# Early scratch and load order ahead of the attention stage, and the last pair of each propagation stage in two halves

### What does this kernel compute?

```python
edge_index = jnp.stack([src, dst])
x = _layernorm(x + _L0_gnn_ref(x, src, dst, edge_weight, W, b, gamma, beta))   # GCN, batch norm, relu
x = _layernorm(x + _L1_gnn_ref(x, ..., src, dst, edge_type_86))                # relational attention
x = _layernorm(x + _L2_gnn_ref(x, edge_index, edge_weight))                    # three propagation steps
x = _layernorm(x + _L3_gnn_ref(x, edge_index, edge_weight1, attr3, attr5, W3)) # tensor product

# L1, by edge: s = h[src], y = h[dst]
msg = einsum("eb,ebo->eo", w_comp[etype], einsum("ei,bio->ebo", s, weight))
a = tanh(relu(sum((s @ A1.T + b1) * (y @ A2.T + b2 + rel_emb[etype]), -1) / sqrt(32)))
h_new = relu(segment_sum(a * msg, dst) + h[src[last_edge]] @ self_loop)        # 0 without an edge

# L2
out = y
for _ in range(3):
    agg = segment_sum(norm[:, None] * out[row], col)
    out = clip(0.9 * agg + 0.1 * y, 0, 1)
```

### What does the change do?

The two early dense steps take their scratch from `planes` (the tile P) instead of `wide`. The types of pair 0 are loaded ahead of B's stores. ScalarE copies the first dense step's turned rows ahead of B's last `root`, and makes the one-hot form of pair 0's types ahead of the dense steps. TensorE turns both halves of pair 0 through the first pair of banks, and waits for the last dense step only after pair 0's attention matmuls; GpSimd waits for the early dense stores ahead of O1. In O1, O2 and O3 the last pair's gathers count on two semaphores, and VectorE works off the pair in two halves. Left out of the diff are the lines that only put `scratch(k)[0]`, `[1]` or `[2]` for `dxt`, `dq` or `do_`.

```diff
-        dxt, dq, do_ = (wide[:, k * DW:(k + 1) * DW] for k in range(3))
+        dense_late = tuple(wide[:, k * DW:(k + 1) * DW] for k in range(3))
+        dense_early = tuple(planes[:, k * DW:(k + 1) * DW] for k in range(3))
+        def scratch(k):
+            return dense_early if isinstance(k, int) and k < EARLY else dense_late
...
+        half_in = {"O1": gathered["D"][0], "O2": gathered["D"][1], "O3": gathered["T"][0]}
+        HALF_IN = GATHER * ROUNDS + 16 * TILES
...
-            rounds(sp, b_round)
...
             dense_load(0)
+            sp.wait_ge(gram_done, 1)
+            load_types(0)
+            rounds(sp, b_round)
             for k in dense_alone("R"):
                 dense_load(k + 1)
                 dense_store(k)
-            sp.wait_ge(d_out, 16 * EARLY)
-            load_types(0)
...
+            pool.wait_ge(d_out, 16 * EARLY)
             for name, prev, table in (("O1", "R", tab_r), ("O2", "O1", tab_o1), ("O3", "O2", tab_o2)):
                 for q in range(2):
                     pool.wait_ge(tabled[prev][q], 16 * PAIRS // 2)
-                for c in range(PAIRS):
+                for c in range(PAIRS - 1):
                     landed(name, c)
                     gather(name, table, i_safe, c, lambda t: P[:, c, t, :])
+                c = PAIRS - 1
+                landed(name, c)
+                for h, arrived in enumerate((half_in[name], gathered[name][c % RING])):
+                    for t in range(TILES * h, TILES * (h + 1)):
+                        nc.gpsimd.indirect_dma_start(
+                            P[:, c, t, :], None, table, bass.IndirectOffsetOnAxis(ap=i_safe[:, c, t:t + 1], axis=0),
+                            bounds_check=None, oob_is_err=False).then_inc(arrived, 16)
...
+                    if last(c + 1):
+                        dense_turned(0)
                     root("B", c)
-            rounds(act, b_round)
...
+            def dense_middle(k):
                 hold(act, d_v1, k + 1)
                 nc.scalar.activation(dstd[:, :], dvar[:, :], ACT.Sqrt, bias=eps[:, 1:2], scale=(1.0 + EPS) / D).then_inc(d_s1, 1)
                 hold(act, d_x2, k + 1)
-                nc.scalar.activation(dq, da, ACT.Relu, scale=1.0 - ALPHA).then_inc(d_relu, 1)
+                nc.scalar.activation(scratch(k)[1], da, ACT.Relu, scale=1.0 - ALPHA).then_inc(d_relu, 1)
                 if not final(k) and not (isinstance(k, int) and k == EARLY - 1):
                     dense_turned(k + 1)
+            def dense_again(k):
                 hold(act, d_c2, k + 1)
...
-            dense_turned(0)
-            for k in dense_alone("R"):
-                dense_square1(k)
-                dense(k)
-            act.wait_ge(d_out, 16 * EARLY)
+            def dense(k):
+                dense_middle(k)
+                dense_again(k)
+            rounds(act, b_round)
+            def take_q(c, j, h):
+                hold(act, q_set, 2 * c + h + 1)
+                for b, lo, hi in ((bank[2], 0, 4), (bank[3], 4, TILES)):
+                    q = b[:, 0:(hi - lo) * QW].rearrange("p (t w) -> p t w", w=QW)
+                    copy(cur[:, j, TILES * h + lo:TILES * h + hi], q[:, :, 0:D])
+                    op = copy(qs[:, TILES * h + lo:TILES * h + hi], q[:, :, D:])
+                op.then_inc(q_out, 1)
...
+                    take_q(c, j, h)
...
+            def first_rows(h):
+                a, b = turns[0]
+                act.wait_ge(turned["R"], h + 1)
+                copy(fx[0:2 * D, h, 0:512], a[0:2 * D, :])
+                copy(fx[0:2 * D, h, 512:CHUNK], b[0:2 * D, 0:CHUNK - 512]).then_inc(fx_set["R"], 1)
             one_hot(0)
-            fetch_r(0, 0)
+            for k in range(2):
+                dense_square1(k)
+                dense(k)
+            for h in range(2):
+                first_rows(h)
+            take_q(0, 0, 0)
+            take_q(0, 0, 1)
             squash(0)
...
+                def last_in_halves(name=name):
+                    c = PAIRS - 1
+                    for h in range(2):
+                        tt, e, n = slice(TILES * h, TILES * (h + 1)), slice(BLOCK * h, BLOCK * (h + 1)), BLOCKS * h
+                        if h == 0:
+                            dve.wait_ge(half_in[name], HALF_IN)
+                        else:
+                            dve.wait_ge(gathered[name][c % RING], GATHER * (ROUNDS - 1) + 16 * TILES)
+                        v.tensor_tensor(msg[:, tt], P[:, c, tt], over(norm2[:, c, tt]), ALU.mult)
+                        settle()
+                        v.transpose(fm[:, e], flat(msg)[:, e])
+                        settle()
+                        v.tensor_tensor_scan(fs[:, e], two(cont, c)[:, e], fm[:, e], 0.0, ALU.mult, ALU.add)
+                        settle()
+                        for q in range(BLOCKS):
+                            v.tensor_copy(blk[:, n + q:n + q + 1], fs[32 * q:32 * q + 32, BLOCK * (h + 1) - 1:BLOCK * (h + 1)])
+                        settle()
+                        here = 2 * BLOCKS * c + n
+                        v.tensor_tensor_scan(run[:, n + 1:n + 1 + BLOCKS], through[:, here:here + BLOCKS], blk[:, n:n + BLOCKS], run[:, n:n + 1],
+                                             ALU.mult, ALU.add)
+                        settle()
+                        for q in range(BLOCKS):
+                            v.tensor_copy(carry[32 * q:32 * q + 32, h:h + 1], run[:, n + q:n + q + 1])
+                        settle()
+                        v.scalar_tensor_tensor(fo[:, e], two(pref, c)[:, e], carry[:, h:h + 1], fs[:, e], ALU.mult, ALU.add)
+                        settle()
+                        v.transpose(flat(msg)[:, e], fo[:, e])
+                        settle()
+                        v.scalar_tensor_tensor(msg[:, tt], Z[:, c, tt, DST:], 1.0 - ALPHA, agg[:, tt], ALU.mult, ALU.add)
+                        settle()
+                        if name != "O3":
+                            op = v.tensor_scalar(P[:, c, tt], msg[:, tt], 0.0, 1.0, ALU.max, ALU.min)
+                            if h:
+                                op.then_inc(stored[name], 1)
+                            settle()
+                            continue
+                        v.tensor_scalar(msg[:, tt], msg[:, tt], 0.0, 1.0, ALU.max, ALU.min)
+                        settle()
+                        v.tensor_tensor(y[:, tt], Z[:, c, tt, DST:], msg[:, tt], ALU.add)
+                        settle()
+                        v.tensor_reduce(ysum[:, tt], y[:, tt], AX.X, ALU.add)
+                        settle()
+                        v.scalar_tensor_tensor(yc[:, tt], over(ysum[:, tt]), 1.0 / D, y[:, tt], ALU.mult, ALU.subtract).then_inc(centered[name], 1)
+                        dve.wait_ge(squared[name], 2 * c + h + 1)
+                        op = v.tensor_reduce(yvar[:, tt], yq[:, tt], AX.X, ALU.add)
+                        if h:
+                            op.then_inc(var_set[name], 1)
+                    if name == "O3":
+                        dve.wait_ge(std_set[name], c + 1)
+                        v.reciprocal(yr[:, 0:PT], ystd[:, 0:PT])
+                        settle()
+                        v.scalar_tensor_tensor(Z[:, c, :, DST:], yc[:, 0:PT], -1.0, over(yr[:, 0:PT]), ALU.mult, ALU.mult).then_inc(stored[name], 1)
+                        settle()
                 def o_round(r, name=name):
                     for j in range(RING):
                         c = RING * r + j
+                        if last(c + 1):
+                            last_in_halves()
+                            return
...
-            def turn(name, rows, h, k):
+            def turn(name, rows, h, k, to=None):
                 for t in range(TILES):
-                    b = turns[h][t // 4]
+                    b = turns[h if to is None else to][t // 4]
                     op = t_.transpose(b[0:k, 128 * (t % 4):128 * (t % 4) + 128], rows[:, TILES * h + t, 0:k], idn[:, :])
...
+                if isinstance(k, int) and k == 0:
+                    pe.wait_ge(bn_used, 2 * PAIRS)
...
-            pe.wait_ge(d_set, EARLY)
...
+            pe.wait_ge(gathered["R"][0], GATHER)
+            pe.wait_ge(d_xt, EARLY)
             for h in range(2):
-                turn_r(0, 0, 0, h)
+                hold(pe, fx_set["R"], h)
+                turn("R", chunk(Z, 0, SRC), h, 2 * D, 0)
+            pe.wait_ge(d_y, EARLY)
             for h in range(2):
                 for t in range(TILES):
                     attend(0, h, t)
+            pe.wait_ge(d_set, EARLY)
```

More of the change, by code:

```diff
@@ L398, in dense_store @@
                 hold(sp, d_set, k + 1)
-                sp.dma_start(dense_rows(out, k), do_).then_inc(d_out, 16)
+                sp.dma_start(dense_rows(out, k), scratch(k)[2]).then_inc(d_out, 16)
             def dense_load(k):
@@ L656, in b_round @@
                         fetch_b(c + 2)
+                    if last(c + 1):
+                        dense_turned(0)
                     root("B", c)
```

(26 more changed lines are left out.)

### What did one profiled run look like?

One profiled execution on the slowest core, in us unless ns is written; L12 is line 12 of the kernel. 1 busy time (PEld: TensorE's weight loads), 2 busy tenths in 40 slices (PEclk: granted clock), 3 DMA queues, 4 the chain that ended last, 5 costly groups with the idle time before them and its releaser, 6 DMA issues. The chain is left out here.

```text
span 2680.7 us, 22213 instructions
## 1 busy us (share of the span) xinstructions
PE 958.8 (36%) x5713; PEld 685.5 (26%) x5713; DVE 1713.5 (64%) x3686; ACT 455.5 (17%) x929; POOL 1855.3 (69%) x1976
## 2 busy tenths in 40 slices
PE   0350000011138488888733333333022023532331
PEld 0350000011138355555422222222011012321121
DVE  3300000177758669999878887888788848876752
ACT  0120000000006233434212212111122102111100
POOL 6777777777742457777457776777677757777776
PEclk9995555555558678888855555555555566666665
DMA  5981000011101211111122222222222211111100
GB/s 110 203 277 20 2 2 2 7 15 14 15 6 31 50 51 34 41 50 37 24 52 62 63 64 61 66 61 56 41 52 53 40 17 23 19 19 19 19 12 11
DMA packets 216507, 120.68 MB, mean 45 GB/s; under 512 B 165684, under 2 KB 196002, under 8 KB 216417
## 3 DMA queue, kind: packets, MB, share of 16 engines
q1 hardware_dynamic: 154209, 95.91, 13.4%
q0 software_dynamic: 56448, 23.80, 6.1%
q10 hardware_dynamic: 5760, 0.02, 0.1%
HBM read 70.36 MB, written 52.04 MB: 46 GB/s over the span
## 5 line engine op out<-in xcount | busy, mean ns | idle before, releaser
L461 POOL DMA_INDIRECT P<-tab_o,i_safe x392 | 388.0, 990 | 146.6 <-issue 123.9
L461 POOL DMA_INDIRECT Z<-tab_b,i_ptr x196 | 200.0, 1020 | 143.4 <-DMA tab_b<-Z 78.1
L461 POOL DMA_INDIRECT Z<-tab_o,i_ptr x196 | 191.6, 978 | 76.6 <-issue 76.6
L461 POOL DMA_INDIRECT P<-tab_r,i_safe x196 | 191.5, 977 | 69.9 <-issue 61.1
L571 POOL DMA_INDIRECT out<-P,i_out x196 | 195.3, 996 | 59.7 <-issue 59.7
L1439 PE MATMUL banks<-wide 128*32 128x33 f32 x784 | 45.6, 244 | 532.3 <-DVE wide L1068 532.3
L461 POOL DMA_INDIRECT Z<-aug,i_src x196 | 190.4, 972 | 63.2 <-issue 61.2
L461 POOL DMA_INDIRECT Z<-x,i_dst x196 | 187.2, 955 | 67.8 <-issue 61.5
L487 POOL DMA_INDIRECT aug<-trow,i_aug x196 | 190.4, 971 | 61.2 <-issue 61.2
L1043 DVE TENSOR_TENSOR sw<-dinv,Z 128x14 f32<-128x14 f32 x14 | 2.8, 201 | 353.9 <-DMA Z<-aug,i_src 353.9
L1216 DVE TENSOR_REDUCE msg<-wide 128x64 f32<-128x1024 f32 (+1 forms) x196 | 191.5, 977 | 2.0
(11 more groups left out here) (286 smaller groups left out, 3050.0 us busy)
## 6 DMA issues: line engine op xcount, KB each, us to landing
aug<-wide SPq DMA_DIRECT2D x31, 450.0 KB
dx<-x SPq DMA_DIRECT2D x40, 320.0 KB, 3.1
out<-wide SPq DMA_DIRECT2D x40, 320.0 KB, 2.4
wide<-x SPq DMA_DIRECT2D x31, 400.0 KB
wide<-etype SPq DMA_DIRECT2D x13, 896.0 KB, 5.1
tab_o<-P SPq DMA_DIRECT2D x28, 224.0 KB, 2.1
P<-tab_o,i_safe POOLq DMA_INDIRECT x392, 2.4
tab_o<-Z SPq DMA_DIRECT2D x28, 224.0 KB, 3.3
```

The lines of the kernel that those rows point to most:

```text
L461: nc.gpsimd.indirect_dma_start(to(t), None, table, bass.IndirectOffsetOnAxis(ap=index[:, c, t:t + 1], axis=0), bounds_check=limit, oob_is_ ...
```

### How long did it take before?

| | |
|---|---|
| time, median of 3 runs | 2680.12 us (2678.27 to 2684.85) |
| the profiled execution's own time | 2682.57 us |
| its span | 2680.7 us |
| busy, share of the span: GpSimd (POOL) | 69% |
| VectorE (DVE) | 64% |
| TensorE (PE) | 36% |
| ScalarE (ACT) | 17% |

### What did the forecast say?

The prediction took VectorE, busy 362 of 402 us, to bound the attention stage, its start set by the border ahead. 2680.1 - 20 (border) - 2 (halves) = 2658 us, range 2652 to 2667 us.

### What happened to the run time?

Run time stayed within half a per cent, down by 0.45%.

The time went from 2682.70 to 2667.83 us (medians of five runs each; ratio 0.9955, 95% interval 0.9943 to 0.9966): 14.9 us less by the medians (9 to 15 us by the interval), where 22 were predicted, and just outside the range of 2652 to 2667 us. The profiled execution after took 2666.99 us, its span is 2665.1 us.

A forecast was written before the change was run, and what follows sets the result against it.

The forecast's parts named there:

- all of the border's gain reaches the end: Attention stage: VectorE, busy 362 of 402 us, sets the pace, so all 20 us won ahead of it reach the end.
- The argument that four pairs are gathered ahead: Attention stage: GpSimd has four pairs gathered ahead, offered in support of the full 20 us reaching the end.
- The strongest way to the other side: Attention stage absorbs the early start as VectorE waits for GpSimd, and halves cost extra: about 2688 us; slower by over 0.3%: 0.02.
- the extra cost that it named for the halves: Within the rival: extra VectorE work of the halves costs some 2.7 us at each of three borders.
- The border itself: Ahead of attention: dense steps end near 922, turnings and copies about 926, VectorE's first product about 941, not 961.09: 20 us.
- the 15.4 us from matmul to product: Start of attention: time from first attention matmul to VectorE's first product, 15.4 us, taken as unchanged.
- The halves: Last pairs of propagation stages: half a pair 4.9 us, first half held by busy VectorE; 0.5 us gain, 2 us in all.

### Why was the prediction right in direction and wrong on what reaches the end?

- **The main cause.** In the attention stage GpSimd's scaling and centring of the rows meet VectorE's tail of a pair (the scan, copies and sums behind its products) by pair 3 instead of from pair 9 on, and that gave back 15.7 of the 24.5 us that the change had won ahead of the stage. VectorE's head start was 24.5 us and GpSimd's only 11.6 us, since GpSimd's gathers still start when the table of the stage before has landed. GpSimd's round there, centring included, was 28.9 us before and 29.5 after; VectorE's pair takes 27.5 when nothing holds it. VectorE therefore came up with GpSimd early, and pairs 3 to 11 took 29.7 us on average. From the start of pair 0 to that of pair 13 the stage grew from 364.2 to 379.9 us; VectorE's new waits for TensorE's products are 12.1 us, and its own instructions grew by 4.2. With GpSimd's centring left out of the changed kernel the same 13 pairs took 361.3 us, and the time was 0.9871 of before's instead of 0.9955.
- **The step that failed** is that, with VectorE setting the stage's pace, all of the border's gain reaches the end: of 24.5 us at pair 0, 8.9 were left at pair 13. VectorE was busy for 362 of 402 us, but that share was taken from a kernel in which it had started late enough to stay clear of GpSimd for nine pairs. The argument that four pairs are gathered ahead looked at the rows only, and not at the round of the engine that also centres. The strongest way to the other side that was named, the stage absorbing the early start because GpSimd becomes what VectorE waits for, is what happened to most of it, in another form: VectorE shows no wait on GpSimd, and the extra cost that it named for the halves did not come. That the time still came near the range is in part luck: the border gave 24.8 us instead of 20, and from pair 13 to the end the lead grew by 6.7 us, where 2 were predicted for the halves.
- **How GpSimd holds VectorE without a wait.** Its operations run beside VectorE's tail of a pair. In the changed kernel it is mostly small copies that grow there, 16.5 us in all instead of 12.8: one that takes 0.16 us alone took 0.89 beside a GpSimd multiplication and ended at 1162.19 + 0.89 = 1163.08, the multiplication at 1163.06. With TensorE's idle time filled the collisions were heavier, and instructions with two operands in SBUF grew too: one that takes 0.62 us took 1.30 beside a GpSimd operation of 0.94 us. The products read from PSUM kept their 0.69 us throughout. The Trainium skill's page "SBUF — State Buffer", section "Who interferes with whom", says that VectorE and GpSimd share one pair of ports under an exclusive lock, which VectorE takes for a copy in a mode that uses both ports, and needs for a second operand in SBUF when GpSimd reads SBUF; the trace agrees in the times, with the copy that ended 0.02 us after GpSimd's operation, but no row shows in which mode the copy ran.
- **The waits for TensorE were a second link, not the root.** In the changed kernel VectorE waited 16.0 us for products, 3.9 before: TensorE, waiting up to 3.4 us for a VectorE whose tail had grown, came back at its half level of 1.2 GHz (granted clock 0.50) just where VectorE needed it, in ten of the 13 pairs against three before. With TensorE's idle time filled by repeated transposes these waits vanished, but VectorE's instructions grew by 13.6 us and the pairs still took 378.1 us in the profiled run; that kernel took 2656.9 us, 0.9923 of before's, but of the 5.6 us by which its span was shorter than the changed kernel's only 1.8 lie in these pairs. With the centring left out and TensorE untouched, the waits fell to 4.4 us. The Trainium skill's page "TensorE: Matmul & The Clock Gate", section "HAM oscillation — how this bites in real kernels", describes a loop in which a wait for a transfer lowers the clock in each turn; here it is a wait for VectorE, and the trace shows the low clock in the product loop in those ten pairs after the change, and before only from pair 10 on.
- **The border itself was right, and undersized.** Predicted was that the early dense steps end at 922, the attention matmuls begin at 926 and VectorE's first product comes at 941. The dense steps ended at 923.8, the matmuls began at 926.75, and the product came at 936.3, since the 15.4 us from matmul to product became 9.6 with most matmuls at the full clock: 24.8 us instead of 20.
- **The halves were undersized as well.** With only the last pair of each propagation stage in halves, and the border as before, the kernel took 2673.6 us, 3 to 9 us less, where 2 were predicted. At the three borders themselves the gain was 0.0, -0.5 and 2.2 us against 0.5, 0.5 and 1 predicted: the sum agrees, its parts do not, and that is luck. A half took 5.1 us (4.9 estimated) and starts late, as VectorE is busy with the pair before. The rest of the gain lies in shorter gathers that no run explains.
- **What stays open.** With six gathers that nothing reads in place of the centring, a GpSimd round of 30.1 us, the 13 pairs took 373.2 us: 27.7 us on average until GpSimd's scaling reached VectorE's tail, 30.5 us from pair 8 on. So a longer round brings GpSimd into the tail, and what holds VectorE there need not be the centring. Why GpSimd settles at about 14 us into the pair in the changed kernel, and how much the centring costs the kernel before, was not measured.

### What carries over to other kernels?

When an engine is made to start earlier, look at what the other engines of that stage gain as well. Here a head start over an engine with a longer round (29.5 against 27.5 us) lasted only until the two met, although in the pairs from there to the last gathers the traces list no wait of either for the other. A busy share of 90% does not make an engine the one that sets the pace; compare the time of one round of each engine, with its issue gaps. Where VectorE and GpSimd both work in SBUF, look at what lies beside what: in the kernel before, in pairs 3 to 8 GpSimd's scaling began 4 to 11 us into the pair, beside VectorE's reads of PSUM, and they took 27.1 to 27.6 us each. Moving the operations there on purpose, or off GpSimd, was not tried.

### What had not been expected of the hardware

- Two engines without a wait between them fell into one period: 29.5 us of GpSimd's round beside 29.7 us a pair of VectorE in the changed kernel (pairs 3 to 11), 30.2 beside 30.1 with TensorE's idle time filled (pairs 7 to 11), 30.3 beside 30.5 with gathers in place of the centring (pairs 8 to 11).
- A VectorE copy of 32 x 2 elements that takes 0.16 us alone took 0.89 us beside one GpSimd multiplication of 0.93 us, and 1.58 us across the end of a gather and a multiplication of 0.95 us behind it.
- At the border, attention matmuls that had run at half the clock ran mostly at the full one: the granted clock went to the full level at about 928 us, against 962 before. In the kernel before TensorE had stood idle for 8.70 us ahead of them; in the changed kernel it was turning rows from 922.49 us on, with pauses of at most 1.1 us.
